# Two-layer residual kernel: weights and Toeplitz blocks as the stationary operand, x moving in 512 columns

**Trace summary.** The page is one execution under the profiler, slowest core; times in us unless marked ns, Lnnn a source line. Parts: engine busy times, 40 slices in busy tenths (PEclk is TensorE's granted clock), DMA queues, the critical chain, the costliest instruction groups (busy, mean ns, idle before and its releaser), DMA issues.

```text
span 222.4 us, 4327 instructions
## 1 busy us (share of the span) xinstructions
PE 214.8 (97%) x1408; PEld 202.4 (91%) x1408; DVE 130.9 (59%) x304; ACT 101.9 (46%) x205; POOL 90.9 (41%) x125
## 2 busy tenths in 40 slices
PE   7799999899999999999999999999999999999995
PEld 2697999799999998999899999999999999999994
DVE  2578755665565566664525656556656666566663
ACT  4534223223438323324223236356777767767760
POOL 5357899900000789400000003324455465554640
PEclk9999999999999999999999999999999999999999
DMA  6989940000000000000005302102567677767743
GB/s 183 297 302 427 420 184 1 3 0 0 0 3 1 0 0 0 0 0 0 0 8 158 132 0 50 47 31 111 174 232 225 223 236 219 233 216 224 239 148 141
DMA packets 12975, 27.07 MB, mean 122 GB/s; under 512 B 2594, under 2 KB 3138, under 8 KB 12066
## 3 DMA queue, kind: packets, MB, share of 16 engines
q1 hardware_dynamic: 12962, 26.91, 35.9%
HBM read 18.43 MB, written 8.47 MB: 121 GB/s over the span
## 4 chain that ended last, share of the span: by engine, by line
PE 88%; DVE 4%; issue 3%; DMA 2%; ACT 1%; SPq 1%; DVEq 0%; ACTq 0%
PE y_ps L602 16%; PE y_ps L604 15%; PE y_ps L603 15%; PE y_ps L698 9%; PE y_ps L699 9%; PE y_ps L697 8%; PE turn_ps L582 7%; PE y_ps L590 3%; DMA x_all<-in_xt 2%; PE lowt_ps L609 2%; DVE xt_lo L743 1%; DVE low_sel L793 1%; ACT xt_hi L464 1%; PE turn_ps L671 1%; DVE low_prod L790 1%
## 5 line engine op out<-in xcount | busy, mean ns | idle before, releaser
L602 PE MATMUL y_ps<-w_hi,xt_hi 128*128 128x416 f32 (+1 forms) x240 | 79.1, 329 | 1.7 <-ACT xt_hi L464 1.2
L603 PE MATMUL y_ps<-w_lo,xt_hi 128*128 128x416 f32 (+1 forms) x240 | 76.0, 317 | 0.0
L604 PE MATMUL y_ps<-w_hi,xt_lo 128*128 128x416 f32 (+1 forms) x240 | 76.0, 316 | 0.0
L441 POOL TENSOR_TENSOR t_lo<-t_raw,t_hi 128x512 fp32r<-128x512 f32 x32 | 41.3, 1289 | 83.2 <-ACT t_hi L472 83.2
L602 PEld LDWEIGHTS y_ps<-w_hi,xt_hi 128*128 128x128 f32 x240 | 45.8, 191 | 3.1 <-issue 1.6
L495 ACT CAST low_stack<-lowt_ps 32x128 fp32r<-32x128 f32 x32 | 8.2, 255 | 83.1 <-PE lowt_ps L609 83.0
L603 PEld LDWEIGHTS y_ps<-w_lo,xt_hi 128*128 128x128 f32 x240 | 45.5, 190 | 0.2
L604 PEld LDWEIGHTS y_ps<-w_hi,xt_lo 128*128 128x128 f32 x240 | 45.3, 189 | 0.2
L697 PE MATMUL y_ps<-t_hi,xt_hi 128*128 128x512 f32 (+1 forms) x124 | 40.8, 329 | 0.0
L698 PE MATMUL y_ps<-t_lo,xt_hi 128*128 128x512 f32 (+1 forms) x124 | 40.0, 323 | 0.0
L743 DVE TENSOR_TENSOR xt_lo<-x_all,xt_hi 128x512 fp32r<-128x512 f32 x30 | 24.1, 804 | 26.7 <-ACT xt_hi L464 26.7
(11 more groups left out here) (125 smaller groups left out, 245.5 us busy)
## 6 DMA issues: line engine op xcount, KB each, us to landing
t_raw<-k_pad SPq DMA_DIRECT2D x32, 256.0 KB, 4.2
out<-x_slot SPq DMA_DIRECT2D x31, 256.0 KB, 3.1
x_all<-in_xt SPq DMA_DIRECT2D x7, 1024.0 KB, 8.6
w_raw<-in_wa SPq DMA_DIRECT2D x3, 336.0 KB, 6.0
x_all<-in_xt SPq DMA_DIRECT2D x2, 256.0 KB, 4.2
x_all<-in_xt SPq DMA_DIRECT2D x1, 512.0 KB, 7.3
out<-x_slot SPq DMA_DIRECT2D x2, 128.0 KB, 1.9
w_raw<-in_wa SPq DMA_DIRECT2D x1, 208.0 KB, 3.1
```

The source lines that it names most:

```text
L441: g.tensor_tensor(t_lo[:, slot, :], t_raw[:, slot, :], f32(t_hi[:, slot, :]), ALU.subtract).then_inc(t_lo_done, 1)
L602: mm(o, hi, w_hi[:, c, w], start=(c == 0), stop=False, skip_group_check=True)
L603: mm(o, hi, w_lo[:, c, w], start=False, stop=False, skip_group_check=True)
L604: return mm(o, lo, w_hi[:, c, w], start=False, stop=False, skip_group_check=True)
```

**Starting point.**

- time, median of 3: 224.54 us
- span of the profiled execution: 222.4 us, granted clock 0.999
- its own time over the span (median): 2.1 us
- TensorE busy: 214.8 us, 97% of the span
- VectorE, ScalarE, GpSimd busy: 130.9, 101.9, 90.9 us
- chain that ended last: TensorE 88%; VectorE 4%; DMA 2%
- pass 2, 150 to 215 us: DMA share 0.66, 211 GB/s
- split of x into its low part (L743), x30: 804 ns each

**Computes.**

```python
# layer 0, for each batch row (labels lab in 0..2 of 5, rank 32)
x = x + x @ W.T + 0.5 * (x @ lora_A[lab]) @ lora_B.T
# layer 1: a kernel K of 512 taps for each head, a causal convolution, a mask by length
K[h] = 2 * Re(sum_n Ct[h, n] * exp(dtA[h, n] * arange(512)))
y    = causal_conv(x, K) + x * D
x    = x + where(position < length, y, 0)
```

**Modification.** The kernel now takes four heads as a group, and x is laid out with four heads times 128 batch rows as 512 columns. In pass 1 chunks of A and W are stationary and x moves, so that the result comes out transposed, one bank for each 128 outputs. A[0] @ B is folded into W at the start, on TensorE in float32 and VectorE; the other four A have A[0] subtracted and make the 128 rows of one low product. Within a group the low products come first; VectorE selects the rows by label, ScalarE and VectorE split them, and B is multiplied in after the second bank. The first group's low products run during the fold of W. Pass 2 takes the transposed x1 as it lies in SBUF (the turning by TensorE and the fill of slots by ScalarE fall away): blocks of the Toeplitz window are stationary, read in reversed order when they are split, and x1 moves in 512, 384, 256 and 128 columns. The blend writes x1 in place, and the output is turned back on the host. ScalarE's three functions for K come in the group with index 3, the product for K ahead of the group with index 5.

```diff
+GH = 4
+G = H // GH
+GL = GH * L
+XS = 8
+TR = 8
+TS = 4
 HALF = L // 2
-WA = L + LOW
-WARM = 10
-XG = 4
-
-
-PIECES = [(0, slice(HALF, WA)), (0, slice(0, HALF)), (1, slice(HALF, WA)), (1, slice(0, HALF)),
-          (2, slice(0, WA)), (3, slice(0, WA))]
-UNROLL = 4
-
-
-ACT_KGEN_HEAD = 12
-DVE_KGEN_HEAD = 16
-PE_KGEN_HEAD = 24
-PE_UNROLL = (PE_KGEN_HEAD - UNROLL) // 2
-T_HEAD = H - 4
+WARM = 8
+FUNCS_G = 3
+KPROD_G = 5
+FOLD_ORDER = (0, 3, 1, 2)
...
+            load_first(0)
+            load_first(1)
+            load_w(FOLD_ORDER[0])
+            load_first(2)
+            load_first(3)
+            sp.dma_start(idx_i[:], idx.rearrange("(o t) b -> o t b", o=1).broadcast_to([P, 2, P]))\
+                .then_inc(idx_load, 16)
+            for c in FOLD_ORDER[1:]:
+                load_w(c)
+            sp.dma_start(x_all[:, 1, :], xt[:, 1, :]).then_inc(x_load[1], 16)
...
+            def low_products(g, c, first, last):
+                o = low_ps[g % 2][:]
+                hi, lo = xs_part(0, g, c, c + 1), xs_part(1, g, c, c + 1)
+                mm(o, a_s[:, 0, c, :], hi, start=first, stop=False)
+                mm(o, a_s[:, 1, c, :], hi, start=False, stop=False)
+                return mm(o, a_s[:, 0, c, :], lo, start=False, stop=last)
+            def y_products(g, m, c, first):
+                o, w = y_ps[m][:], slice(m * P, (m + 1) * P)
+                hi, lo = xs_part(0, g, c, c + 1), xs_part(1, g, c, c + 1)
+                mm(o, w_s[:, 0, c, w], hi, start=first, stop=False)
+                mm(o, w_s[:, 1, c, w], hi, start=False, stop=False)
+                return mm(o, w_s[:, 0, c, w], lo, start=False, stop=False)
+            def times_b(g, m):
+                pe.wait_ge(stack_hi, 2 * g + 2)
+                pe.wait_ge(stack_lo, g + 1)
+                mm(y_ps[m][:], b_stack[:, m * P:(m + 1) * P], low_stack[:, g % 2, :],
+                   start=False, stop=True).then_inc(y_done, 1)
+            def bank_free(g, m):
+                if m % 2 == 0:
+                    pe.wait_ge(y_act, 2 * (g - 1) + m // 2 + 1)
+                else:
+                    pe.wait_ge(y_dve, 2 * (g - 1) + m // 2 + 1)
             pe.wait_ge(warm_zero, 1)
             for _ in range(WARM):
+                mm(k_bank[:, 0, :], warm[:, 0:P], warm[:], start=True, stop=True)
...
+            pe.wait_ge(fold_load, 32)
+            for c in range(CH):
+                rows = slice(c * RANK, (c + 1) * RANK)
+                last = mm(fold_ps[c], a0[rows, :], b_raw[rows, :], start=True, stop=True)
+            last.then_inc(folded, 1)
+            for c in range(CH):
+                pe.wait_ge(x_hi_done, c + 1)
+                pe.wait_ge(x_lo_done, c + 1)
+                pe.wait_ge(a_lo_done, 1 if c == 0 else 2)
+                last = low_products(0, c, c == 0, c == CH - 1)
+            last.then_inc(low_done, 1)
+            for i, c in enumerate(FOLD_ORDER):
+                pe.wait_ge(w_lo_done, i + 1)
+                for m in range(CH):
+                    if i == 0 and m == 3:
+                        pe.wait_ge(w_added, 2)
+                    last = y_products(0, m, c, i == 0)
+                    if i == CH - 1 and m == CH - 1:
+                        last.then_inc(x_used, 1)
+                    if i == CH - 1 and m > 0:
+                        if m == 1:
+                            pe.wait_ge(b_lo_done, 1)
+                        times_b(0, m - 1)
+            times_b(0, CH - 1)
...
+            for g in range(1, G):
+                if g == KPROD_G:
+                    pe.wait_ge(k_factors, 1)
+                    for n in range(NG):
+                        pq = phase[:, NQ + n * HG * LA:NQ + (n + 1) * HG * LA]
+                        mm(k_ps[:, n, :], pq, phase[:, n * HG * LB:(n + 1) * HG * LB], start=True,
+                           stop=False, skip_group_check=True)
+                        at_zero = k_ps[:, n, :].rearrange("p (h b) -> p h b", b=LB)[:, :, LB - 1]
+                        last = mm(at_zero, k_d[:, n * HG:(n + 1) * HG, :].rearrange("o h a -> o (h a)"),
+                                  k_one[:], start=False, stop=True, skip_group_check=True)
+                    last.then_inc(k_product, 1)
+                pe.wait_ge(x_hi_done, splits(g))
+                pe.wait_ge(x_lo_done, splits(g))
+                if g >= 2:
+                    pe.wait_ge(sel_done, g - 1)
+                for c in range(CH):
+                    last = low_products(g, c, c == 0, c == CH - 1)
+                last.then_inc(low_done, 1)
+                for m in range(CH):
+                    bank_free(g, m)
+                    for c in range(CH):
+                        last = y_products(g, m, c, c == 0)
+                    if m == CH - 1:
+                        last.then_inc(x_used, 1)
+                    if m == 1:
+                        times_b(g, 0)
+                    if m >= 1:
+                        times_b(g, m)
...
+            def toeplitz(part, u, lag):
+                return t_s[:, part, u, lag * P:(lag + 1) * P]
+            def pass2(h, o, first, last_chunk):
+                s, u = h % XS, h % TS
+                for lag in range(last_chunk + 1):
+                    lo_chunk = max(0, first - lag)
+                    n = (last_chunk - lag - lo_chunk + 1) * P
+                    at = (lo_chunk + lag - first) * P
+                    y = o[:, at:at + n]
+                    hi, lo = (xs[:, part, s, lo_chunk * P:lo_chunk * P + n] for part in range(2))
+                    t_hi, t_lo = (toeplitz(part, u, lag) for part in range(2))
+                    mm(y, t_hi, hi, start=lag == 0, stop=False)
+                    mm(y, t_lo, hi, start=False, stop=False)
+                    last = mm(y, t_hi, lo, start=False, stop=lag == last_chunk)
+                last.then_inc(y2_done, 1)
+            for h in range(H):
+                pe.wait_ge(x1_hi_done, h + 1)
+                pe.wait_ge(x1_lo_done, h + 1)
                 pe.wait_ge(t_hi_done, h + 1)
                 pe.wait_ge(t_lo_done, h + 1)
+                if h == 0:
+                    pe.wait_ge(y_act, 2 * G)
+                elif h == 1:
+                    pe.wait_ge(y_dve, 2 * G)
+                elif h >= 4:
+                    pe.wait_ge(blended, h - 3)
+                if h < H - 1:
+                    pass2(h, y_ps[h % 4][:], 0, CH - 1)
+                else:
+                    pass2(h, y_ps[h % 4][:], 2, 3)
+                    pass2(h, low_ps[0][:], 0, 1)
...
+            def add_w(i):
+                c = FOLD_ORDER[i]
+                if i == 0:
+                    dve.wait_ge(folded, 1)
+                dve.wait_ge(w_plus, i + 1)
+                v.scalar_tensor_tensor(w_raw[:, c, :], fold_ps[c], LORA_SCALING, w_raw[:, c, :],
+                                       ALU.mult, ALU.add).then_inc(w_added, 1)
+            def split_w_lo(i):
+                c = FOLD_ORDER[i]
+                dve.wait_ge(w_hi_done, i + 1)
+                v.tensor_tensor(w_s[:, 1, c, :], w_raw[:, c, :], f32(w_s[:, 0, c, :]), ALU.subtract)\
+                    .then_inc(w_lo_done, 1)
+            def select_low(g):
+                low = low_ps[g % 2]
+                dve.wait_ge(low_done, g + 1)
+                if g >= 1:
+                    dve.wait_ge(stack_hi, 2 * g)
+                first = lab_first[0:RANK, :].unsqueeze(1).to_broadcast([RANK, GH, P])
+                step(v.tensor_tensor(by_token(low_sel[:]), by_token(low[0:RANK, :]), first, ALU.mult))
+                for l in range(2, NLAB):
+                    mask = lab_mask[0:RANK, l, :].unsqueeze(1).to_broadcast([RANK, GH, P])
+                    ins = v.copy_predicated(by_token(low_sel[:]), mask,
+                                            by_token(low[(l - 1) * RANK:l * RANK, :]))
+                    if l < NLAB - 1:
+                        step(ins)
+                    else:
+                        ins.then_inc(sel_done, 1)
...
+            add_w(0)
+            split_x_lo(0, 2, 3, 3)
+            split_x_lo(0, 3, 4, 4)
+            split_w_lo(0)
+            add_w(1)
+            split_w_lo(1)
...
+            select_low(0)
+            add_w(2)
+            split_w_lo(2)
+            add_w(3)
+            split_w_lo(3)
+            split_stack(0)
...
+            for g in range(1, G):
+                if g + 1 < G:
+                    split_x_hi(g + 1, 0)
+                    split_x_hi(g + 1, 1)
                 else:
+                    for h in range(2):
+                        split_t_hi(h)
+                        split_x1_hi(h)
+                stack_highs(g)
+                if g == FUNCS_G:
+                    act.wait_ge(k_args, 1)
+                    s.activation(half_a[:], half_a[:], ACT.Tanh).then_inc(k_funcs, 1)
+                    s.activation(mag, mag, ACT.Exp).then_inc(k_funcs, 1)
+                take_y(g, 0)
+                if g == FUNCS_G:
+                    s.activation(phase[:], phase[:], ACT.Sin, scale=2.0 * math.pi).then_inc(k_funcs, 1)
```

(289 more changed lines are left out.)

387 lines of the change are left out of this document (123 added, 264 removed).

**Forecast.** TensorE was taken to set the end: 30 (first group) + 104 (seven later groups) + 3.6 (K product) + 4 (wait) + 59.5 (pass 2) + 2.7 (end) = 204 us span, 206 us time, range 199 to 213.

**Effect.** New time over old: 0.9502, so faster.

| | before | after |
|---|---|---|
| time, median | 224.66 us | 212.97 us |
| ratio to before, 95% interval | | 0.9502 (0.9449 to 0.9555) |
| span of the profiled execution | 222.4 us | 210.6 us |
| first four heads end | 25.5 us | 29.7 us |
| pass 2 starts | 145.92 us | 146.35 us |

What follows compares the result with a forecast made beforehand.

Steps and rivals of the forecast that it cites:

- a gain of some 4 us in pass 1: Pass 1: a group of four heads at 14.9 us against 16.2, less a start, K product and wait of 30, 3.6 and 4.
- The matmul pace: Pass 1 on TensorE: 64 products of 512 columns per four heads, 14.9 us against 16.2; seven later groups need 104 us.
- The first group's 30 us: Start of pass 1: the group waits for data, W's fold and VectorE, and ends near 30 us.
- The fold of W: First group, on TensorE: four float32 matmuls, about 4 us.
- The wait for VectorE between two chunks of W: First group: VectorE selects the low part between W's second and third chunk, about 4 us without matmuls.
- the product for K "costs about 3.6 us as before": Pass 1 on TensorE: the product for K keeps its earlier length, about 3.6 us.
- a wait of some 4 us ahead of it: Ahead of the product for K: TensorE waits some 4 us, as the sine ends about 14 us into the fourth group.
- GpSimd's part: GpSimd's work from the last of ScalarE's functions to the factors for K: 19.9 us, as before the change.
- a pass-2 head of 1.86 us: Pass 2 on TensorE: 2.32 us a head less 0.46 for turning x gives 1.86; 59.5 us for the pass.
- VectorE was to fit into a pass-2 head: Pass 2: VectorE's blend of 0.74 us and split of about 0.8 fit in each head's 1.86 us.

**Why the prediction was right in direction and too low by 7 us.**

The kernel became faster by 11.7 us (224.66 to 212.97 us); forecast were 206 us as the likeliest time, with 213 as the upper end.

**The main cause of the gain: pass 2 no longer turns x on TensorE.** Its 32 heads take 61.7 us instead of 73.8, 12.1 less, while pass 2 starts at 146.35 us against 145.92 before, so that pass 1 brought nothing. With the four transposes a head put back alone, the kernel took 225.8 us, the time of the kernel before. The prediction had this cause, but also counted on a gain of some 4 us in pass 1 that did not arrive.

**Where pass 1's gain went.** The matmul pace came as forecast: a group of four heads takes 14.7 us (14.9 were forecast, 16.2 before). Over the 28 later heads, without the product for K, that saves 116.9 - 103.2 = 13.7 us, the old kernel's own waits and two of pass 2's turnings (0.44 us each) among them. Of this 4.2 are lost in the first group, which ends at 29.7 us (30 were forecast) instead of 25.5, and 9.9 around the product for K: 13.43 us there instead of 3.57.

The first group's 30 us came out, but not by its parts, and so in part by luck. The fold of W took TensorE 1.6 us (7.72 to 9.27) where about 4 were put. The wait for VectorE between two chunks of W was 2.7 us instead of about 4, and the nine products behind it took 3.7 us at a granted clock of 0.56, some 1.7 more than at the 0.23 us each of the others. No run changed this stretch, so what it would give back is not shown.

**The step that failed: the product for K "costs about 3.6 us as before", with a wait of some 4 us ahead of it.** These two terms, 7.6 us, measured 13.43: a wait of 5.28 us, a product of 6.69, and 1.46 more in the twelve low products behind it. The wait was right in kind and a little short: GpSimd's part took 21.9 us instead of 19.9, of which 2.3 were a wait for VectorE's reciprocal. With the reciprocal taken ahead of VectorE's selection of the low rows that wait was gone, but the part still took 21.1 us and TensorE still waited 4.5. The larger miss is that the wait for GpSimd's factors was priced as idle time only. TensorE had no work for 5.3 us, its granted clock was then 0.51 (the level of 1.2 GHz) from 94 to 104 us, and everything in that stretch took about twice as long. With the same wait filled with matmuls that nobody reads, the product took 3.8 us and the time fell to 207.7 us. With ScalarE's functions and VectorE's reciprocal one group earlier there was no wait at all, the product took 3.6 us, and the time was 203.05 us: the episode cost 9.9 us.

The Trainium skill, "TensorE: Matmul & The Clock Gate", section "What's actually happening", says that "the default state is throttled, and activity releases the throttle". This case's trace agrees: 0.51 behind the wait, 1.00 when the wait is filled. The lower clock lasted through the 6.7 us of the product, though.

**A smaller miss: a pass-2 head of 1.86 us.** It takes 1.93, which over 32 heads is 2.2 us. The forecast took the whole 0.46 us of the turning off the head. But a product of 128 columns takes 0.06 us when its weights are already there and 0.11 when it must wait for their load (the loads start 0.10 to 0.12 us apart there), and the product that follows such a group pays 0.05 us as well: 0.28 us for the first one of the next head. Before, the turns stood there and this cost was part of their 0.46: with the transposes put back, the first product took 0.23 us again. The Trainium skill, same page, section "LDWEIGHTS (loading the stationary operand)", gives a load the columns divided by 1.2 in nanoseconds, which makes an estimate of 107 ns for 128; the 0.11 us of the trace agree.

**What was right by a narrower margin than it looked.** VectorE was to fit into a pass-2 head with 0.74 + 0.8 us. It measured 0.74 + 1.35, in records that overlap a little, and has no pause between 150 and 198 us. Still it does not set the pace: with the four transposes put back (0.46 us) a head grew to 2.31 us, where a pace set by VectorE would have hidden part of them. The blend starts 0.6 us behind the end of its products at the third head (152.67 against 152.05 us) and late in the pass (200.84 against 200.22) alike, and the next-to-last heads, for which VectorE has nothing left to split, take 1.92 to 1.93 us as well.

Of the 7 us, 5.8 lie in the two terms of the product for K and 2.2 in the head of pass 2; each other term came out within 1 us. The sum with measured terms: 29.7 + 103.2 + 13.4 + 61.7 + 2.5 at the end = 210.5 us, against a span of 210.6; the time is 2.4 us longer.

**What to carry to other kernels.**

Price a wait of TensorE twice: as idle time, and as the work behind it at half the clock; here 5.3 us of wait cost 9.9. Not every wait is followed by the lower clock: with the functions one group earlier, a wait of 0.4 us in the last group was followed by products at 0.23 us. When a stage gets shorter, follow every side chain that ends in it (here ScalarE's functions, GpSimd, VectorE's reciprocal) by its own length, since it does not shorten with the stage; and start such a chain earlier rather than asking for its result later, for a later result moves the queue behind it (208.25 us against 203.05).

**What the runs showed of the hardware that was not expected.**

VectorE's split of x1 took 0.69 us with one input in PSUM (L748 of before) and, in pass 2 of the changed kernel, 1.35 us with both in SBUF beside GpSimd's subtraction of 1.28 us. The input in PSUM is not what makes it short: the first split of x1, at 132.38 us, both inputs in SBUF, took 0.68 us, and GpSimd's next subtraction starts only at 132.84. In pass 1 a split of 1,024 columns, both inputs in SBUF, took 1.23 us while GpSimd had nothing to do and 1.98 us beside it (at 81.47 and 89.85 us). Where VectorE started first, GpSimd paid: beside the split at 75.24 us, 1.23 us long, an operation of GpSimd took 1.19 us, where others of its kind and size around it took 0.22 to 0.34. The lines on the timelines of VectorE and then GpSimd:

```profile
75.24 1.23 DVE L667 TENSOR_TENSOR xs<-x_all,xs 128x1024 fp32r<-128x1024 f32 x1 [0.22 <-ACT xs L437]
...
132.38 0.68 DVE L712 TENSOR_TENSOR xs<-x_all,xs 128x512 fp32r<-128x512 f32 x1
```

```profile
75.35 1.19 POOL L298 TENSOR_SCALAR tmp<-tmp 128x32 f32<-128x32 f32 x1
```

The timelines of pass 2, GpSimd and then VectorE, show how they take turns:

```profile
191.38 1.28 POOL L407 TENSOR_TENSOR t_s<-t_raw,t_s 128x512 fp32r<-128x512 f32 x1 [0.65 <-ACT t_s L455]
193.30 1.28 POOL L407 TENSOR_TENSOR t_s<-t_raw,t_s 128x512 fp32r<-128x512 f32 x1 [0.64 <-ACT t_s L455]
```

```profile
191.85 1.35 DVE L712 TENSOR_TENSOR xs<-x_all,xs 128x512 fp32r<-128x512 f32 x1
193.13 0.75 DVE L781 COPY_PREDICATED x_all<-len_mask,y_ps 128x512 f32<-128x512 int32 x1
```

GpSimd ends at 192.66 us and VectorE's split about 0.5 us later, somewhat less than the 0.68 us that it took alone. The Trainium skill, "SBUF — State Buffer", section "SBUF: two separate sides", describes a pair of ports that VectorE and GpSimd share under an exclusive lock, taken also by a VectorE operation with two SBUF inputs; these rows agree. No run here took GpSimd out of pass 2, so the split's length without it there stays untried.

The lower clock also lasted through work: behind the 5.3 us of wait the product for K ran for 6.7 us at 1.2 GHz, and the level rose only some 2.7 us into the dense products behind it (0.43 us each until 103.6 us, then 0.23).
